# Maxima of two heads by pairs of half-height matmuls, in bank pairs

## What was changed

The maxima get operands of their own, with four products of parts in 64 rows (`K_PART_X`, `Q_PART_X`); two heads lie above each other in the 128 partitions. A maximum unit is now a pair of matmuls, one from rows 0 to 63 and one from rows 64 to 127, each into a bank of its own, and VectorE reduces both banks in one instruction. The causal mask of the self maxima is added by a matmul of the identity with a mask of 128 columns, in place of VectorE's masked reduction. There are two bank pairs for these units (banks 4 to 7), bank 3 accumulates, and scores rotate through banks 0 to 2. Scores keep their operands of 98 rows, in two buffers in place of four. Units stand at places given by hand, `UNIT_PLACES`, in place of those that prices gave.

```diff
+K_PART_X = [0, 1, 0, 1]
+Q_PART_X = [0, 0, 1, 1]
+SLOTS_X = len(K_PART_X)
+HALF = SLOTS_X * D
+PAIRS = G // 2
...
-        mask_qk = sb(es, "mask_qk", [P, T], BF16)
+        mask_qk = sb(es, "mask_qk", [P, P], BF16)
...
+        kc_x = [sb(sc, "kc_x0", [P, PAIRS, S], BF16)]
+        q_x = [sb(sc, "q_x0", [P, PAIRS, T], BF16)]
+        k_x = [sb(sc, "k_x0", [P, PAIRS, T], BF16)]
+        cq_x = [sb(sc, "cq_x0", [P, PAIRS, T], BF16)]
+        v_sb = [sb(sc, "v_sb0", [P, KTILES, G, DA])]
...
-        ACC_BANK, MISC_BANK, MISC_BANKS = 4, 5, 3
+
+        SCORE_BANKS, ACC_BANK, MISC_BANK, MISC_PAIRS = 3, 3, 4, 2
...
-        SELF_MAX = [("smax", h, qts) for h in range(G) for qts in ((0, 2), (1,), (3,))]
-        CROSS_MAX = [("cmax", h, qt, c) for h in range(G) for qt in range(NQ) for c in range(NFULL)]
-        CROSS_MAX += [("crem", qt) for qt in range(NQ)]
+        SELF_MAX = [("smax", j, qts) for j in range(PAIRS) for qts in ((0, 2), (1,), (3,))]
+        CROSS_MAX = [("cmax", j, qt, c) for j in range(PAIRS) for qt in range(NQ) for c in range(NFULL)]
+        CROSS_MAX += [("crem", qts) for qts in ((0, 1), (2, 3))]
         SMAX_T, CMAX_T = ("smax_t",), ("cmax_t",)
-        PRE_UNITS = SELF_MAX + CROSS_MAX[:6] + [SMAX_T] + CROSS_MAX[6:]
-        STEP_ORDER = PRE_UNITS[:3] + [CMAX_T] + PRE_UNITS[3:]
+        PRE_UNITS = SELF_MAX + CROSS_MAX[:3] + [SMAX_T] + CROSS_MAX[3:]
+        STEP_ORDER = [CMAX_T] + PRE_UNITS
...
+                self.at = static % MISC_PAIRS
+                self.banks = slice(MISC_BANK + 2 * self.at, MISC_BANK + 2 * self.at + 2)
...
+        UNIT_PLACES = [0, 0, 3, 4, 6, 8, 12, 17, 20, 23, 25, 27, 28, 30, 32, 35, 37, 40, 41, 47, 50, 51, 55, 57, 60, 62,
+                       65, 67, 70, 72, 75, 76, 79, 80]
+        assert len(UNIT_PLACES) == STEP_UNITS
+        OUTPUT_PIECES = {6: ("turn", 1, 1), 7: ("invert", 1, 1), 10: ("back", 1, 1),
+                         16: ("turn", 0, 0), 17: ("invert", 0, 0)}
...
+            for k, (at, u) in enumerate(zip(UNIT_PLACES, STEP_ORDER)):
+                if not last or u == CMAX_T:
+                    dealt[at].append((k, u))
             return dealt
...
+        def score_bank(g, t, h):
+
+            return ((g * KTILES + t) * G + h) % SCORE_BANKS
...
+            def load_x_operands(s, slot, slots=range(SLOTS_X)):
+                r0 = s * GR
+                for n in slots:
+                    for dst, src, part in ((k_x, self_d[1], K_PART_X[n]), (q_x, self_d[0], Q_PART_X[n]),
+                                           (kc_x, kc_d, K_PART_X[n]), (cq_x, self_d[2], Q_PART_X[n])):
+                        sp.dma_start(dst[slot][n:P:SLOTS_X, :, :],
+                                     src[part, bass.ds(r0, GR), :].rearrange("(j x) t -> x j t", x=2 * D)
+                                     ).then_inc(x_operands_loaded[slot], 16)
...
-                    if not (last and g > 0):
-                        load_qk(s + HG - 1, (g + HG - 1) % HG)
+                    if not end:
+                        load_qk(s + 1, (g + 1) % 2)
+                    if not (last and g >= HG - 2):
+                        load_x_operands(s + 2, g % 2)
...
-            def scores(b, g, t, h, guarded):
+            X_DMAS = 4 * SLOTS_X * 16
+
+            def scores(b, g, t, h, first=False):
 
                 ctx, j, lo, keys = tile_of(t)
                 s = b * HG + g
+                if h == 0 and t == 0:
+
+                    pe.wait_ge(qk_loaded[g % 2], (b * (HG // 2) + g // 2) * QK_DMAS + QK_DMAS)
                 if h == 0 and t in (0, NQ):
 
-                    pe.wait_ge(ones_set[g], 2)
+                    pe.wait_ge(ones_set[g % 2], 2)
                     pe.wait_ge(maxrow_set[t // NQ], s * 32 + 32)
-                if guarded:
-
-                    pe.wait_ge(probs_ready, (s * KTILES + t - 1) * G + h + 1)
+
+                n = (g * KTILES + t) * G + h
+                back = SCORE_BANKS if n >= SCORE_BANKS - 1 else 2
+                if not first or n >= SCORE_BANKS:
+
+                    pe.wait_ge(probs_ready, b * HG * KTILES * G + n - back + 1)
                 lhs, rhs = (kc_sb, cq_sb) if ctx else (k_sb, q_sb)
-                nc.tensor.matmul(ps[0:keys, h, lo:T], lhs[g][0:ROWS_M, h, j * P:j * P + keys],
-                                 rhs[g][0:ROWS_M, h, lo:T], start=True, stop=True).then_inc(scores_ready, 1)
+                nc.tensor.matmul(ps[0:keys, score_bank(g, t, h), lo:T], lhs[g % 2][0:ROWS_M, h, j * P:j * P + keys],
+                                 rhs[g % 2][0:ROWS_M, h, lo:T], start=True, stop=True).then_inc(scores_ready, 1)
...
+                banks = [ps[:, n, :] for n in range(unit.banks.start, unit.banks.stop)]
                 if unit.has_before:
 
                     pe.wait_ge(misc_used[unit.at], unit.before)
+
+                def pair(queries, keys, j, q0, k0, at, w, masked=False):
+
+                    for half, bank in enumerate(banks):
+                        rows2 = slice(half * HALF, half * HALF + HALF)
+                        mm = nc.tensor.matmul(bank[:, at:at + w], queries[ng][rows2, j, q0:q0 + P],
+                                              keys[ng][rows2, j, k0:k0 + w], start=True, stop=not masked)
+                    return mm
+
                 if kind[0] == "smax":
-                    _, h, qts = kind
+                    _, j, qts = kind
                     at = 0
                     for qt in qts:
-                        w = (qt + 1) * P
-                        mm = nc.tensor.matmul(bank[:, at:at + w], q_sb[ng][0:ROWS, h, qt * P:w], k_sb[ng][0:ROWS, h, 0:w],
-                                              start=True, stop=True)
-                        at += w
+                        pair(q_x, k_x, j, qt * P, 0, at, (qt + 1) * P, masked=True)
+                        at += (qt + 1) * P
+                        for bank in banks:
+                            mm = nc.tensor.matmul(bank[:, at - P:at], ident_b[:, :], mask_qk[:, :], start=False, stop=True)
                 elif kind[0] == "cmax":
-                    _, h, qt, c = kind
-                    mm = nc.tensor.matmul(bank[:, :], cq_sb[ng][0:ROWS, h, qt * P:(qt + 1) * P],
-                                          kc_sb[ng][0:ROWS, h, c * BANK:(c + 1) * BANK], start=True, stop=True)
+                    _, j, qt, c = kind
+                    mm = pair(cq_x, kc_x, j, qt * P, c * BANK, 0, BANK)
                 elif kind[0] == "crem":
-                    _, qt = kind
-                    for h in range(G):
-                        mm = nc.tensor.matmul(bank[:, h * REM:(h + 1) * REM], cq_sb[ng][0:ROWS, h, qt * P:(qt + 1) * P],
-                                              kc_sb[ng][0:ROWS, h, NFULL * BANK:S], start=True, stop=True)
+                    _, qts = kind
+                    for n, (qt, j) in enumerate((qt, j) for qt in qts for j in range(PAIRS)):
+                        mm = pair(cq_x, kc_x, j, qt * P, NFULL * BANK, n * REM, REM)
...
-                bank, used = unit.bank, misc_used[unit.at]
+                banks, used = ps[:, unit.banks, :], misc_used[unit.at]
                 if kind[0] == "smax":
-                    _, h, qts = kind
-                    dve.sem_inc(smax_seen, 1)
+                    _, j, qts = kind
                     at = 0
                     for qt in qts:
                         w = (qt + 1) * P
 
-                        ins = nc.vector.tensor_tensor_reduce(
-                            out=bank[:, at:at + w], in0=bank[:, at:at + w], in1=mask_qk[:, T - w:T], scale=1.0, scalar=MASKED,
-                            op0=ALU.add, op1=ALU.max, accum_out=mx_s[:, qt, h:h + 1])
+                        ins = nc.vector.tensor_reduce(out=mx_s[:, qt, 2 * j:2 * j + 2], in_=banks[:, :, at:at + w], op=ALU.max,
+                                                      axis=AX.X)
                         at += w
                     ins.then_inc(used, 1)
                     if kind == SELF_MAX[-1]:
@@ -1238,14 +1244,15 @@
 
                         two_parts(0, mx_s, s * 3 + 4)
                 elif kind[0] == "cmax":
-                    _, h, qt, c = kind
-                    nc.vector.tensor_reduce(out=mx_c[:, c, qt * G + h:qt * G + h + 1], in_=bank[:, :], op=ALU.max,
-                                            axis=AX.X).then_inc(used, 1)
+                    _, j, qt, c = kind
+                    at = qt * G + 2 * j
+                    nc.vector.tensor_reduce(out=mx_c[:, c, at:at + 2], in_=banks, op=ALU.max, axis=AX.X).then_inc(used, 1)
...
-                    _, qt = kind
-                    nc.vector.tensor_reduce(out=mx_c[:, NFULL, qt * G:(qt + 1) * G],
-                                            in_=bank[:, 0:G * REM].rearrange("p (h k) -> p h k", k=REM), op=ALU.max,
-                                            axis=AX.X).then_inc(used, 1)
+                    _, qts = kind
+                    nc.vector.tensor_reduce(
```

(124 more changed lines are left out.)

2 lines of the change are left out of this document (removed).

## What the kernel has to compute

```
x (8, 512, 256), ctx (8, 1601, 128), 16 heads of D = 16
xn = layernorm(x)
q, k, v = heads(xn @ W + b);  att = causal(q k^T / 4)
y  = softmax(att) v
qc = heads(xn @ Wcq + bcq);  kc, vc = heads(ctx @ W + b)
y += softmax(qc kc^T / 4) vc
x  = x + y @ Wp + bp
xn = layernorm(x);  c = in_c
for each of the 8 rows xt of xn:      # (512, 256) each
    f, i = sigmoid(xt wf' + c uf' + bf), sigmoid(xt wi' + c ui' + bi)
    c = f c + i tanh(xt wc' + c uc' + bc)
out = x + tanh(xn wo' + c_final uo' + bo)
```

## Baseline

| | |
|---|---|
| median of 3 runs | 2056.38 us (2055.92 to 2057.57) |
| the profiled execution | 2058.06 us, span 2056.3 us |
| TensorE (PE) busy | 1946.7 us, 95% |
| VectorE (DVE) busy | 1641.2 us, 80% |
| ScalarE (ACT) busy | 1252.6 us, 61% |
| chain that ended last | PE 88%; DVE 4%; issue 3%; ACT 2% |

### Profiler output for the unedited kernel

The page is one execution under the profiler, slowest core; times in us unless marked ns, Lnnn a source line. Parts: engine busy times, 40 slices in busy tenths (PEclk is TensorE's granted clock), DMA queues, the critical chain, the costliest instruction groups (busy, mean ns, idle before and its releaser), DMA issues.

```text
span 2056.3 us, 38846 instructions
## 1 busy us (share of the span) xinstructions
PE 1946.7 (95%) x10784; PEld 730.5 (36%) x10784; DVE 1641.2 (80%) x3636; ACT 1252.6 (61%) x2544; POOL 347.0 (17%) x449
## 2 busy tenths in 40 slices
PE   6999899999999999999999999999999999699993
PEld 4666323333332333233233323332333332255552
DVE  6888889999898999799889879997999996153445
ACT  3444157777776777677677767776777777321122
POOL 4666520011000000001001000000000111111112
PEclk9999789999999999999999999999999999899997
DMA  4999842222222222222222222322222220000002
GB/s 166 333 333 348 290 112 63 62 64 78 77 77 68 74 63 63 64 63 63 64 63 77 77 64 73 84 63 63 63 63 63 63 78 6 24 21 10 20 0 82
DMA packets 115879, 184.05 MB, mean 90 GB/s; under 512 B 17248, under 2 KB 85344, under 8 KB 115424
## 3 DMA queue, kind: packets, MB, share of 16 engines
q1 hardware_dynamic: 114960, 179.55, 28.0%
q10 hardware_dynamic: 720, 2.11, 0.3%
HBM read 115.18 MB, written 61.68 MB: 86 GB/s over the span
## 4 chain that ended last, share of the span: by engine, by line
PE 88%; DVE 4%; issue 3%; ACT 2%; DMA 1%; POOL 0%; DVEq 0%; SPq 0%; ACTq 0%; POOLq 0%
PE ps L926 24%; PE ps L905 20%; PE ps L948 17%; PE ps L943 4%; PE ps L1045 4%; PE ps L1054 4%; PE ps L840 4%; PE ps L1024 3%; DVE mx_c L1242 2%; PE ps L852 2%; PE ps L835 2%; PE ps L855 1%; ACT probs L744 1%; PE ps L960 1%; DMA v_d<-v_st 1%
## 5 line engine op out<-in xcount | busy, mean ns | idle before, releaser
L744 ACT ACTIVATE probs<-ps 128x512 f32<-128x512 f32 (+4 forms) x2176 | 1040.5, 572 | 396.1 <-PE ps L905 395.6
L1242 DVE TENSOR_REDUCE mx_c<-ps 128x1 f32<-128x512 f32 x1536 | 957.1, 680 | 104.3 <-PE ps L948 100.5
L948 PE MATMUL ps<-kc_sb,cq_sb 96*128 96x512 bf16 x1536 | 543.2, 391 | 3.2 <-ACT neg L755 2.6
L905 PE MATMUL ps<-cq_sb,kc_sb 98*128 98x512 bf16 (+1 forms) x1664 | 541.1, 379 | 1.7 <-issue 1.3
L926 PE MATMUL ps<-probs,v_sb 128*17 128x512 f32 (+4 forms) x4352 | 539.7, 568 | 1.3 <-issue 0.2
L948 PEld LDWEIGHTS ps<-kc_sb,cq_sb 96*128 96x128 bf16 x1536 | 123.7, 97 | 465.2 <-issue 217.8
L1231 DVE CUSTOM_DVE_ANT_0 ps<-ps,mask_qk 128x128 f32<-128x128 f32 (+3 forms) x512 | 236.0, 519 | 60.7 <-PE ps L943 56.6
L905 PEld LDWEIGHTS ps<-cq_sb,kc_sb 98*128 98x128 bf16 (+1 forms) x1664 | 161.8, 99 | 185.9 <-ACT probs L744 50.4
L607 POOL TENSOR_SCALAR_AFFINE_SELECT probs<-probs 128x512 f32<-128x512 f32 x128 | 81.2, 634 | 860.2 <-ACT probs L744 860.1
L943 PE MATMUL ps<-k_sb,q_sb 96*128 96x128 bf16 (+3 forms) x512 | 136.3, 323 | 13.9 <-DVE mx_s L1231 12.2
L905 PE MATMUL ps<-q_sb,k_sb 98*128 98x256 bf16 (+3 forms) x512 | 126.4, 316 | 13.5 <-issue 13.5
(11 more groups left out here) (96 smaller groups left out, 1457.8 us busy)
## 6 DMA issues: line engine op xcount, KB each, us to landing
kc_sb<-kc_d SPq DMA_DIRECT2D x192, 200.1 KB, 3.1
kc_d<-kc_st SPq DMA_DIRECT2D x16, 1200.8 KB, 6.4
v_d<-v_st SPq DMA_DIRECT2D x8, 2312.0 KB, 11.0
v_sb<-v_d SPq DMA_DIRECT2D x32, 578.0 KB, 4.3
k_sb<-k_d SPq DMA_DIRECT2D x192, 64.0 KB, 2.7
q_sb<-q_d SPq DMA_DIRECT2D x192, 64.0 KB, 2.5
cq_sb<-cq_d SPq DMA_DIRECT2D x192, 64.0 KB, 2.3
ctx_in<-in_ctx_t SPq DMA_DIRECT2D x8, 800.5 KB, 13.0
```

What stands on the lines that cost most here:

```text
L744: nc.scalar.activation(buf[0:keys, h, lo:T], ps[0:keys, h, lo:T], ACT.Exp, scale=float(1.0 / np.sqrt(D))).then_inc(probs_ready, 1)
L905: nc.tensor.matmul(ps[0:keys, h, lo:T], lhs[g][0:ROWS_M, h, j * P:j * P + keys], rhs[g][0:ROWS_M, h, lo:T], start=True, stop=True).then_in ...
L948: mm = nc.tensor.matmul(bank[:, :], cq_sb[ng][0:ROWS, h, qt * P:(qt + 1) * P], kc_sb[ng][0:ROWS, h, c * BANK:(c + 1) * BANK], start=True, ...
L1242: nc.vector.tensor_reduce(out=mx_c[:, c, qt * G + h:qt * G + h + 1], in_=bank[:, :], op=ALU.max, axis=AX.X).then_inc(used, 1)
```

## Expected

The prediction took TensorE to bound attention; about 3.5 us saved a step over 32 steps, 112 us, plus some 8 us of maxima before the first step, made 120 us, so 1936 us, range 1875 to 2040.

## Timing with the edit

Run time went up by 1.4%.

The kernel became slower: 2085.8 us (median of 4 runs, 2083.45 to 2088.05) against 2056.98 us, a ratio of 1.014 with a 95% interval of 1.0122 to 1.0157. That is 28.8 us. The span of the profiled execution is 2082.6 us.

A forecast was written before the change was run, and what follows sets the result against it.

The forecast's parts named there:

- TensorE bounds attention: Attention from 600 to 1000 us: TensorE busy 391.5 of 400 us, VectorE 351.6, ScalarE 292.1; a step takes 47.3 us.
- halves of the array overlap: Maxima on TensorE: two matmuls in halves of 64 rows run side by side, a pair in about 0.22 us.
- The gross saving: Maxima of a step on TensorE: about 13 us together, half as pairs, saving 6.5 us, before masks and height changes.
- 0.9 us for masks: Self maxima: sixteen mask matmuls of 128 columns add back about 0.9 us of TensorE a step.
- 8 us at the start: Maxima ahead of the first step, which VectorE bounds: some 8 us saved.
- the price of the changes of height: TensorE between full-height and half-height matmuls: 0.05 to 0.1 us for each of 30 units, 1.5 to 3 us a step.
- the waits from three score banks: Attention steps: three score banks in place of four, and VectorE units of 1.2 us, cost about 0.5 us of new waits.
- The forecast's own sum: Attention: net 2.6 to 4.1 us a step, waits about 0.5, so about 3.5 us over 32 steps, 112 us; 120 with start.
- the start and VectorE: Some 8 us saved before the first step; VectorE's 24 reductions about 1.16 us each, some 36 us a step, under 43.
- The other side: TensorE: halves don't overlap, each step pays 0.9 us masks, 1.5 us changes; about 2130 us; chance of slower 0.14.

## Review

### Why the prediction was wrong

I forecast 1936 us with 0.83 for faster; it was 2085.8 us, slower, outside the range of 1875 to 2040 us. The main cause of the measured outcome: each change of TensorE between full-height scores and half-height pairs costs 0.10 us (starts 0.32 us apart in place of 0.22 us), the pairs stand one by one between scores, and so they pay back all that the overlap saves. With the pair replaced by one full-height matmul, which takes the same 0.22 us without a change of height, the kernel took 1953.2 us, 133 us less than the changed kernel; with two full-height matmuls, no overlap and no changes of height, it took 2090.5 us, the same within 5 us. So the gain was lost in the ordinary steps: at the full clock one takes 46.4 us, before 46.1 us, and 42.3 us with one full-height matmul in place of the pair. The slowdown itself lies mostly in six of the 32 steps. The last step, which has no maxima and so no pairs, takes 5.4 us more, as a fourth score in a row now waits for one of three banks. The five steps that begin a batch and hold a stretch at the half clock take 14.3 us more together; these stretches are 68.5 us long in all in place of 47.6 us, which at half speed is at most 10 us of it.

- **Right: TensorE bounds attention, and halves of the array overlap.** The trace after has both matmuls of a pair start within 0.004 us of each other, and the pair lasts 0.39 us like one. The Trainium skill, "TensorE: Matmul & The Clock Gate", Part 3, has such tiles run concurrently, with about 4 ns from one tile's start to the next; this trace agrees. The gross saving was near too: with one full-height matmul standing in for each pair, so without changes of height, and with four score banks the kernel took 1885.5 us, 173 us under before; 6.5 us saved less 0.9 us for masks, over 32 steps, with 8 us at the start, is 187 us.
- **Wrong, and decisive: the price of the changes of height.** I allowed 1.5 to 3 us a step, 0.05 to 0.1 us once for each unit. A unit among scores pays 0.10 us on the way in and again on the way out, and self maxima with full-height masks between them pay more often: in the trace a step has 101 changes of arrangement in place of 38. The 63 more are 6.3 us, as much as the 6.5 us that the overlap was to save; measured as a difference of kernels it is 133 us, 4.1 us a step. Part of the rest went into waits: with one full-height matmul in place of the pair, the weight loads of scores waited 499 us for ScalarE from 350 to 1700 us, in the changed kernel 398 us. A price could have been estimated beforehand: the passage from scores to the 17-column products of the kernel before, which is a change of arrangement too, was already 0.31 us in place of 0.22 us.
- **Wrong in size: the waits from three score banks.** I allowed 0.5 us a step. With full-height single matmuls, four banks instead of three took the time from 1953.2 to 1885.5 us, 2.1 us a step; in the kernel before, three banks instead of four cost 91 us. ScalarE takes about 0.54 us for an exponential of 512 columns (230.5 us busy for 430 in the changed kernel), so with three banks the fourth score of a tile waits unless other work of TensorE lies between. That also closes the obvious way out: with the pairs moved next to the products, where they need fewer changes, the kernel took 2199 us.
- **The sum of the measured terms.** 173 us gained, 68 us lost to three banks, 133 us lost to changes of height: 28 us slower. These are differences of kernels measured one after another, from the kernel before to the changed one, so they meet the measured 28.8 us by construction and are no proof of it. They also depend on the order in which they are taken, as the 91 us in place of 68 shows.
- **The forecast's own sum.** After 0.5 us of waits, the net of 2.6 to 4.1 us a step leaves 2.1 to 3.6 us. I went on with 3.5 us, nearly the best case; the middle, 2.85 us, would have given 1957 us.
- **Small: the start and VectorE.** The first products of attention begin at 272.6 us in place of 274.5 us, 1.9 us earlier and not 8. VectorE's reductions took 1.18 us each, not 1.16, and it did not bound the steps.
- **The other side.** My strongest way to a slower kernel had the halves not overlap, and charged 1.5 us a step for the changes, the low end of what I had allowed. The kernel was slower with the halves overlapping fully. A cost that I had named as unpriced, and then priced at once a unit, deserved a far larger chance for slower.

Open: the price of the mask matmuls was not taken apart; they are in every one of these kernels but the ones made from the kernel before. The clock has a small part in it: over the whole execution the changed kernel spent 156.5 us at the half clock, the kernel before 129.0 us and the one with a full-height matmul in place of the pair 144.7 us. At half speed that is at most 14 us of the difference to the kernel before and 6 us of the 133 us. When a batch begins, TensorE stops for 2 to 3 us and a stretch at the half clock follows; why it grew from 10.2 us, in most batches, to 13.7 us is open. So is what changes of height would cost with four score banks: four banks for scores, one to accumulate and two pairs are more than the eight there are.

### What to carry to other kernels

Packing two small matmuls side by side saves time only net of the changes of arrangement around them: here 0.10 us each way against 0.22 us saved for 512 columns, so single pairs between full-height matmuls gain next to nothing. Runs of pairs, or all work in one arrangement, would pay for fewer changes; no run here had them without other waits. Look in the timeline at the distance of starts, not at busy time, and at a passage that already changes the arrangement for its price. And count the accumulator banks that a change takes from another ring: one score bank less cost 2.1 to 2.8 us in each step of some 46 us.

### What the runs showed that I had not expected

TensorE's busy time hid all of it: it read 391.5 of 400 us before and 388.1 after, though a pair keeps only 0.39 us of busy time where the starts of the scores around it lie 0.65 us apart. Matmul ends are modelled and overlap, so gaps of 0.10 us stay inside "busy".

The clock was lower with half-height singles. With the kernel before's maxima cut from 96 to 64 rows, the granted clock fell to 0.84 from 600 to 1000 us, 0.98 before, while PE was busy for 393.5 of 400 us; at the half clock the same passage between score and unit takes 0.54 us in place of 0.32 us. In the changed kernel, whose halves run in pairs, it stayed at 0.97. These runs don't tell why.
